# Scale and shift of a batch norm, moved to ScalarE for every second group of edges

## The edit

In groups with odd k (k is the group's number modulo 4) VectorE no longer applies scale and shift. ScalarE reads the turned products from PSUM twice: once as Abs and once as Relu, each with `scale` and `bias` set to the batch norm's columns. The Relu is written to `z_buf`, where softplus takes the maximum with 0 as before. A new semaphore, `l1b_relu`, tells when the PSUM banks of an odd group have been read. Even groups are as before. Two semaphores of the setup stage are merged into one to make room.

```diff
-            def lb_logs(t, k, age):
+            def lb_logs(t, k, age, turn):
                 if age < 2 * ITER:
                     a = log_buf[:, k % 2, :]
-                    act.wait_ge(s.l1b_normed, t + 1)
                     if age >= 2:
                         act.wait_ge(s.l1b_softplus, t - 1)
-                    act.activation(a, z_buf[:, k, :], ACT.Abs).then_inc(s.l1b_act, 1)
+                    if k % 2 == 0:
+                        act.wait_ge(s.l1b_normed, turn * 2 + (k // 2 + 1))
+                        act.activation(a, z_buf[:, k, :], ACT.Abs).then_inc(s.l1b_act, 1)
+                    else:
+                        y = ps_flat[:, 1024:2048]
+                        act.wait_ge(s.l1b_turned, t + 1)
+                        act.activation(a, y, ACT.Abs, bias=bn_col[:, 1:2], scale=bn_col[:, 0:1]).then_inc(s.l1b_act, 1)
+                        if age >= 4:
+                            act.wait_ge(s.l1b_back, t - 3)
+                        act.activation(z_buf[:, k, :], y, ACT.Relu, bias=bn_col[:, 1:2], scale=bn_col[:, 0:1]).then_inc(s.l1b_relu, 1)
                     act.wait_ge(s.l1b_act, t * 3 + 1)
                     act.activation(a, a, ACT.Exp, scale=-1.0).then_inc(s.l1b_act, 1)
...
-            def lb_turn(g, q, turn, age):
+            def lb_turn(g, q, turn, age, half=0):
                 pe.wait_ge(y_in[q], turn * 16 + 16)
                 if age >= 2:
-                    pe.wait_ge(s.l1b_normed, g - 1)
+                    pe.wait_ge(s.l1b_relu if q % 2 else s.l1b_normed, half)
...
-            def lb_step(t, k, age):
-                if age < 2 * ITER:
+            def lb_step(t, k, age, turn):
+                if age < 2 * ITER and k % 2 == 0:
                     dve.wait_ge(s.l1b_turned, t + 1)
                     if age >= 4:
                         dve.wait_ge(s.l1b_back, t - 3)
                     dve.tensor_scalar(z_buf[:, k, :], ps_flat[:, (k % 2) * 1024:(k % 2) * 1024 + 1024], scale, shift, ALU.mult, ALU.add).then_inc(s.l1b_normed, 1)
+                if age < 2 * ITER:
                     if age >= 4:
                         dve.wait_ge(s.l1b_sums, t - 3)
                     one_hot(dve, lb_hot[k], t).then_inc(s.l1b_hot, 1)
                 if 1 <= age <= 2 * ITER:
                     z = z_buf[:, (k - 1) % 4, :]
                     dve.wait_ge(s.l1b_act, t * 3)
-                    dve.wait_ge(s.l1b_normed, t)
+                    dve.wait_ge(s.l1b_normed if k % 2 else s.l1b_relu, turn * 2 + (k + 1) // 2)
                     dve.scalar_tensor_tensor(z, z, 0.0, log_buf[:, (k - 1) % 2, :], ALU.max, ALU.add).then_inc(s.l1b_softplus, 1)
```

More of the change, by code:

```diff
@@ L242, in build @@
             "bias_loaded",
-            "x_clean",
             "x_loaded",
@@ L342, in build @@
             "l1b_normed",
+            "l1b_relu",
             "l1b_act",
@@ L658, in _ @@
             pool.iota(scr_i[:, 0:TB], [[P, TB]], base=0, channel_multiplier=1).then_inc(s.iotas_made, 1)
-            pool.memset(x_n[:, FULL_W, :], 0.0).then_inc(s.x_clean, 1)
+            pool.memset(x_n[:, FULL_W, :], 0.0).then_inc(s.zeros_made, 1)
             pool.wait_ge(s.zeros_made, 1)
@@ L732, in _ @@
         def _(act):
-            act.wait_ge(s.x_clean, 1)
+            act.wait_ge(s.zeros_made, 2)
             act.wait_ge(s.ea_loaded0, 16 * 8)
@@ L865, in _ @@
             for k in range(4):
-                lb_logs(k, k, k)
+                lb_logs(k, k, k, 0)
             with act.Fori(1, ITER // 2) as i:
                 for k in range(4):
-                    lb_logs(i * 4 + k, k, 4)
-            lb_logs(2 * ITER, 0, 2 * ITER)
+                    lb_logs(i * 4 + k, k, 4, i)
+            lb_logs(2 * ITER, 0, 2 * ITER, 0)
             act.wait_ge(s.dst_turned, 1)
@@ L1196, in lb_products @@
                 if age + 1 < 2 * ITER:
-                    lb_turn(t + 1, (k + 1) % 4, turn + (k + 1) // 4, age + 1)
+                    lb_turn(t + 1, (k + 1) % 4, turn + (k + 1) // 4, age + 1, turn * 2 + (k + 1) // 2)
                 if 2 <= age:
@@ L1212, in _ @@
                 lb_products(2 * ITER + k, k, 0, 2 * ITER + k)
-            pe.wait_ge(s.l1b_normed, 2 * ITER)
+            pe.wait_ge(s.l1b_normed, ITER)
+            pe.wait_ge(s.l1b_relu, ITER)
             for b in range(SB):
@@ L1613, in _ @@
             for k in range(4):
-                lb_step(k, k, k)
+                lb_step(k, k, k, 0)
             with dve.Fori(1, ITER // 2) as i:
                 for k in range(4):
-                    lb_step(i * 4 + k, k, 4)
+                    lb_step(i * 4 + k, k, 4, i)
             for k in range(3):
-                lb_step(2 * ITER + k, k, 2 * ITER + k)
+                lb_step(2 * ITER + k, k, 2 * ITER + k, ITER // 2)
             dve.wait_ge(s.l1b_added, 2 * ITER + 1)
```

## The computation

```python
z = jnp.concatenate([atom_features[dst], atom_features[src], edge_features], axis=1)
signal = jax.nn.softplus(_batchnorm(z @ W_core.T + b_core, gamma_core, beta_core))
gate = jax.nn.sigmoid(_batchnorm(z @ W_filter.T + b_filter, gamma_filter, beta_filter))
message = gate * signal
nbr_sumed = jax.ops.segment_sum(message, dst, num_segments=atom_features.shape[0])
return atom_features + nbr_sumed
```

## Where the time went without the edit

| | |
|---|---|
| time, median of 3 | 14837.96 us (14833.63 to 14841.61) |
| profiled execution | 14940.95 us, span 14939.1 us |
| mean granted TensorE clock | 0.644 |
| first and last scale-and-shift instruction (L1596) | 6369.0 and 7468.8 us |
| VectorE busy over the whole span | 6695.0 us (45%) |
| ScalarE busy over the whole span | 2723.1 us (18%) |
| TensorE matmuls busy over the whole span | 8307.1 us (56%) |
| GpSimd busy over the whole span | 8996.6 us (60%) |

### One profiled run, no edit

The page is one execution under the profiler, slowest core; times in us unless marked ns, Lnnn a source line. Parts: engine busy times, 40 slices in busy tenths (PEclk is TensorE's granted clock), DMA queues, the critical chain, the costliest instruction groups (busy, mean ns, idle before and its releaser), DMA issues.

```text
span 14939.1 us, 182194 instructions
## 1 busy us (share of the span) xinstructions
PE 8307.1 (56%) x46670; PEld 7582.8 (51%) x46671; DVE 6695.0 (45%) x13205; ACT 2723.1 (18%) x6542; POOL 8996.6 (60%) x8046
## 2 busy tenths in 40 slices
PE   5777787765555555578845555563333334333334
PEld 5777777754445444477745554463333333333333
DVE  6444444434444444489945565564222223222223
ACT  0111111101111111266623333340000000000000
POOL 3888888873556655500037777754666664666664
PEclk7666666666666667799967677775555555555555
DMA  4333333332333333332212222221111111111111
GB/s 91 18 18 18 18 18 18 18 51 68 97 96 98 98 99 96 99 100 98 94 47 66 66 68 67 67 65 27 23 23 23 23 23 26 23 23 23 23 23 23
DMA packets 851085, 769.36 MB, mean 51 GB/s; under 512 B 652784, under 2 KB 660804, under 8 KB 848965
## 3 DMA queue, kind: packets, MB, share of 16 engines
q0 software_dynamic: 446272, 333.87, 16.1%
q1 hardware_dynamic: 249485, 294.83, 5.9%
q10 hardware_dynamic: 155282, 140.11, 3.1%
HBM read 569.49 MB, written 197.82 MB: 51 GB/s over the span
## 4 chain that ended last, share of the span: by engine, by line
issue 23%; another core or an unknown queue 19%; PE 18%; POOL 15%; DVE 10%; DMA 8%; DVEq 5%; ACT 1%; ACTq 0%; POOLq 0%; SPq 0%
POOL lane_tab L679 9%; DMA lane_tab<-rows,idx 7%; POOL tab L703 6%; PE ps L1127 3%; PE ps L1153 3%; PE ps L1128 3%; DVEq L469 2%; DVE acc_w L1797 2%; DVEq L458 1%; DVE buf_d L469 1%; PE ps L1192 1%; PE ps L1178 1%; PE ps L1168 1%; PE ps L1113 1%
## 5 line engine op out<-in xcount | busy, mean ns | idle before, releaser
L703 POOL DMA_INDIRECT tab<-gcn_tab,idx x3136 | 2983.1, 951 | 1807.3 <-issue 1232.9
L679 POOL DMA_INDIRECT lane_tab<-rows,idx x1664 | 2598.3, 1561 | 616.8 <-issue 616.8
L703 POOL DMA_INDIRECT tab<-att_tab,idx x1568 | 1739.2, 1109 | 1923.1 <-DVEq L1684 1311.1
L1168 PE MATMUL ps<-tab,buf_d 128*128 x3328 | 795.2, 387 | 2162.6 <-issue 2121.8
L1168 PEld LDWEIGHTS ps<-tab,buf_d 128*128 128x128 f32 x3328 | 781.0, 320 | 2249.3 <-issue 2249.3
L1797 DVE TENSOR_TENSOR acc_w<-acc_w,ps 128x512 f32 x416 | 286.1, 688 | 3395.9 <-remote 3108.7
L693 POOL DMA_INDIRECT buf_b<-src_tab,idx x832 | 825.6, 992 | 749.4 <-ACT idx L813 296.4
L693 POOL DMA_INDIRECT acc_w<-src_tab,idx x832 | 838.0, 1007 | 598.0 <-ACT idx L813 335.1
L1065 PE MATMUL ps<-ident,srcg 128*128 128x128 f32 x3328 | 721.9, 405 | 659.6 <-DVE srcg L1430 655.1
L1168 PE MATMUL ps<-tab,buf_a 128*128 x3328 | 762.8, 424 | 531.7 <-issue 403.3
L1168 PEld LDWEIGHTS ps<-tab,buf_a 128*128 128x128 f32 x3328 | 725.9, 330 | 650.5 <-issue 650.1
(11 more groups left out here) (283 smaller groups left out, 16942.2 us busy)
## 6 DMA issues: line engine op xcount, KB each, us to landing
y_stash<-buf_c SPq DMA_DIRECT2D x208, 512.0 KB
tab<-y_stash SPq DMA_DIRECT2D x208, 512.0 KB, 3.3
aux<-dst_rows ACTq DMA_DIRECT2D x104, 512.0 KB
buf_b<-dst_rows ACTq DMA_DIRECT2D x104, 512.0 KB
tab<-gcn_tab,idx POOLq DMA_INDIRECT x3136
aux<-in_edge_attr_dram ACTq DMA_DIRECT2D x848, 32.0 KB
aux<-in_edge_attr_dram SPq DMA_DIRECT2D x848, 32.0 KB
lane_tab<-rows,idx POOLq DMA_INDIRECT x1664
```

The lines of the kernel that those rows point to most:

```text
L679: pool.indirect_dma_start(lane_tab[k][:, :], bass.IndirectOffsetOnAxis(ap=idx[:, b, u:u + 1], axis=0), rows[:, b, u, 0:D1], None, compute_ ...
L703: pool.indirect_dma_start(to[k][:, u, :], None, table[:, :], bass.IndirectOffsetOnAxis(ap=idx[:, k % RING, u:u + 1], axis=0)).then_inc(row ...
L1168: last = pe.matmul(ps_flat[:, bass.ds(rel[u] + q * 512, D)], g_hot[q][:, u, :], g_ring[:, bass.ds(at[u], D)], start=False, stop=True, skip ...
```

## A guess before measuring

The prediction took a loop through VectorE, TensorE and ScalarE, 5.23 us a group, as the bound. The Relu would lose 0.8 - 0.26 = 0.54 us a pair, 56 us for 104 pairs, giving 14,894 us, range 14,850 to 14,935.

## Measured

Slower: a run takes 0.99% more time than it did.

The kernel after takes 15040.15 us (median of 4 runs, 14973.02 to 15109.27) and the kernel before 14839.78 us (4 runs, 14833.63 to 14901.12). The ratio is 1.0099 with a 95% interval of 1.0067 to 1.0132, so the change costs 1.0%, or 147 us (99 to 196) of 14839.78. The two medians alone lie further apart, 200 us or a quotient of 1.0135. The text goes by the ratio, because the same two kernels, measured once more on one chip with 6 and 11 runs, gave 1.0097. The profiled execution took 15032.04 us, with a span of 15030.2 us.

The account below looks back on a forecast made before the run.

Parts of the forecast that it names:

- VectorE is not the limit: Second pass: VectorE waits 0.26 us for the gate per group, so relief gains nothing; opposite case 14,775 us, faster 0.09.
- second loop: Second pass: gate, Abs, Exp, Ln on ScalarE, then softplus, accumulation, messages on VectorE; 0.26 us to spare.
- The price of the Relu: ScalarE, odd groups, between Abs and Exp: instruction 1.05 us, about 0.1 us overlapping, addition put at 0.8 us.
- Nothing else moves: Rest of the kernel: no further cost, as ScalarE has 1.50 us idle per group and banks are read in time.
- longer loop: Second pass, way from gate through ScalarE to messages: Relu adds 0.54 us per pair of groups, 56 us for 104 pairs.
- first loop: Second pass: messages, TensorE's sums and turn back, next gate, messages again; sets the period of 5.23 us a group.

## Looking back

### Why the prediction was wrong, though its direction was right

The kernel was forecast at 14,894 us, 56 us slower; by the ratio it was 147 us slower. The second pass, called the stage here, grew from 1102.9 to 1277.1 us in the profiled executions, by 174 us.

**VectorE is not the limit.** The prediction held that VectorE, nearly always busy in this stage, only keeps pace with a loop of messages, TensorE's sums and turn back, ScalarE's gate, and messages again, at 5.23 us a group. That held. With the Relu left out and VectorE relieved of 128 us of the stage's work, the stage took 1103.0 us against 1102.9 before, and the kernel 1.0008 times the time before (0.9982 to 1.0035).

The Trainium skill, Perfetto Trace Analysis, "Identifying the Most-Contended Engine", says to optimize the engine with the highest occupancy first. VectorE's was the highest here, 1012.85 of 1102.9 us, and the measurement decides the other way: relieving it alone gave nothing.

**The Relu lies on the second loop.** The prediction held that the way from a gate through Abs, Exp, Ln, softplus and accumulation to the messages had only 0.26 us to spare, and that a Relu put into it lengthens the period. That held too. With the same Relu done one group earlier, in ScalarE's idle time before the gate, the stage took 1105.2 us and the kernel 1.0018 times the time before (0.9985 to 1.0052).

**The price of the Relu was too low.** It was put at 0.8 us. The form that reads SBUF takes 1.05 us and about 0.1 us can overlap, which makes 0.95; no row stood behind the further 0.15 us. Gate to softplus grew by 1.10 us, since the Relu starts 1.09 us after the Abs, and Exp 1.08 us after the Relu, where Exp had followed the Abs directly. Abs and Relu from PSUM with scale and bias columns take 1.20 us each. The row for a plain copy of the same shape from PSUM, in another stage of the kernel before, had been there to read:

```profile
L901 ACT ACTIVATE buf_d<-ps 128x1024 f32<-128x1024 f32 x66 | 67.6, 1024 | 382.8 <-remote 283.8 <-PE ps L1244 83.0 <-issue 16.0
```

The forms with the two columns take some 0.18 us more than this 1.024. For a pair of groups the cost was 0.77 us, not 0.54, and 80 us for 104 pairs, not 56. (1.10 - 0.26 would be 0.84; the 0.07 us between were not followed.) With 80 us the forecast would have been 14,918 us, so this alone does not explain the measured time.

The Trainium skill, ScalarE: Activation LUTs, "What ACT_TABLE_LOAD costs", says that each per-partition operand, like these two, adds about 93 ns to an activation and that back-to-back ones overlap by about 93 ns. The trace agrees: 0.18 us for two of them, and a start 1.09 us after one that takes 1.20 us, an overlap of 0.11 us.

**"Nothing else moves" is the step that failed.** It put every cost beyond the longer loop at nothing, and TensorE's clock was such a cost. The messages of every second group came later, so TensorE waited some 1.3 to 1.4 us for them in nearly every pair. Its granted clock fell again and again from 2.4 to 1.2 GHz: its mean over the stage was 0.84 and 0.85 in two executions of the changed kernel and 0.95 before. TensorE's sums and turn back are part of the first loop, so the lower clock is paid in full: a pair with such a stretch took 12.40 us for 11.21.

The main cause of the measured outcome is thus the Relu's place, and it costs twice: about 80 of the stage's 174 us by the longer loop, and the other 94 by the clock that TensorE's new idle time brought down. With the wait filled by transposes done twice, on the same chip, the stage fell from 1276.7 to 1186.4 us in the profiled executions, the clock rose from 0.85 to 0.93, and the kernel's median fell by 65 us, from 15250.82 to 15185.94 us.

The Trainium skill, TensorE: Matmul & The Clock Gate, "A second HAM failure mode: psum-queue depth-cycling", tells of a kernel whose short idle stretches between groups of matmuls make the clock swing between its two rates. The trace here shows such a swing too, with waits of 1.3 to 1.4 us for the messages.

### What to carry to other kernels

Before moving work from the busiest engine to an idle one, find the loops that set the period and see where the work lands: the same 1.2 us Relu cost 1% of the kernel on one side of the gate and nothing that could be measured on the other. VectorE was busy for 92% of the stage, but it waited a little in every round for the same producer, and relieving it gave only idle time. Such a small wait that comes back in every round is worth following before work is moved. A new wait of TensorE inside a loop that TensorE itself closes should be priced twice, once as the wait and once as the clock it may lose.

### What the runs showed of the hardware

TensorE's granted clock fell with the idle time that it was given. Before, apart from the stage's first and last groups, it waited at most 0.7 us at a time, and the clock was 0.95 over the stage. With one wait of about 1.34 us in nearly every pair it was 0.84 to 0.85. With that wait cut to 0.46 us, in a kernel with the same 11.2 us pair, it was 0.93. The filling shortened the longest wait and the idle time as a whole together, so these runs do not tell which of the two counts. Extra TensorE work whose result was thrown away made the kernel faster than the same kernel without it (15185.94 against 15250.82 us), if still slower than before (15105.72 us).

An activation of 128x1024 elements on ScalarE took 1.05 us from SBUF, 1.02 us as a plain copy from PSUM, and 1.20 us from PSUM with both scale and bias as columns.
